# A second node stage on 128 partitions, destination logits from one product per tile, and output in blocks of 128

### What does this kernel compute?

```python
def _L0_gnn_ref(...):
    ...
    ex = jnp.exp(qk - seg_max[row])
    seg_sum = jax.ops.segment_sum(ex, row, num_segments=N)
    alpha = ex / (seg_sum[row] + 1e-16)
    ...
    msg_j = W_v[:, None, :] * h_values[col] @ wvl_w + wvl_b
    msg_j = alpha[:, :, None] * msg_j
    aggr = jax.ops.segment_sum(msg_j, row, num_segments=N).reshape(N, HID)
    out = node_attr @ cen_w + cen_b + aggr
    out = ssp(out) @ out_w + out_b            # ssp(x) = softplus(x) - log 2
    mu = jnp.mean(out, -1, keepdims=True)
    var = jnp.var(out, -1, keepdims=True)
    return (out - mu) / jnp.sqrt(var + 1e-05) * ln_g + ln_b

def _L1_gnn_ref(...):
    feat = (x @ fc_w.T).reshape(n, nh, dh)    # nh = 8 heads, dh = 64
    el = jnp.einsum('nhd,hd->nh', feat, attn_l)
    er = jnp.einsum('nhd,hd->nh', feat, attn_r)
    e = jax.nn.leaky_relu(el[src] + er[dst], NEG_SLOPE)
    ...                                       # softmax of e over the edges of each dst
    msg = alpha[:, :, None] * feat[src]
    rst = jax.ops.segment_sum(msg, dst, num_segments=n)
    ...                                       # batch norm, two dense layers, batch norm

edge_index = jnp.stack([src, dst])
h = jnp.maximum(_layernorm(x, axis=-1), 0.0)
x = x + _L0_gnn_ref(h, edge_index, ...)
h = jnp.maximum(_layernorm(x, axis=-1), 0.0)
x = x + _L1_gnn_ref(h, src, dst, ...)
```

### Which lines change?

The node stage is written anew. Nodes lie on 128 partitions in 25 blocks of 128, in five steps of five blocks. The products take the node data as the stationary side, so that nodes come out on partitions; biases are a further row of the weights beside a row of ones in the data, and the denominators come out of the same product as the sums. Whole arrays are 128 x 1600. Softplus is cut into the five steps, steps are double-buffered in PSUM, and the loops are unrolled. The bf16 parts of the destination logits lie side by side, so that a tile needs one product of 24 columns, and VectorE adds the three parts when it takes the result out of PSUM. The two products that folded 64 partitions to 128 are gone. The output loop has five steps of five blocks of 128. The load of the records sorted by destination (128 x 440 x 34 fp32), in an earlier stage, is issued in two halves by two engines. Tables and tiles of nodes are sized accordingly.

```diff
@@ -752,15 +751,24 @@
             psF = [banks(nc, st2, f"psFS{k}", [P, 4 * P]) for k in (0, 1)]
             s_sd, s_link, s_hi, s_flat, s_copied, s_lines = (
                 sem(k) for k in ("s_sd", "s_linkHS", "s_hiS", "s_flatS", "s_copiedS", "s_linesS"))
+            def sorted_half(engine, k):
+                cut = slice(k * (NT // 2), (k + 1) * (NT // 2))
+                engine.dma_start(sd[:, cut, :], E.sd.rearrange("p (t f) -> p t f", f=E.RD)[:, cut, :]).then_inc(s_sd, 16)
+
             with nc.Block() as block:
                 @block.sync
                 def _(sp):
-                    sp.dma_start(sd[:, :, :], E.sd.rearrange("p (t f) -> p t f", f=E.RD)).then_inc(s_sd, 16)
-                    sp.wait_ge(s_sd, 16)
+                    sorted_half(sp, 0)
+                    sp.wait_ge(s_sd, 32)
                     for k, lines in enumerate((E.line_src, E.line_dst)):
                         sp.wait_ge(s_copied, k + 1)
                         sp.dma_start(lines.rearrange("o (c t) e -> t (o c) e", c=4), flat[:, k]).then_inc(s_lines, 16)
...
@@ -1293,10 +1301,14 @@
 def phase_nodes1(nc, E, a, sem):
+    N, NB = E.N, E.NB2
+    H, H1 = 4, 8
+    V = B + H
+    QB = 5
+    n = NB // QB
+    assert n * QB == NB
+    CW = QB * P
+    full, left = divmod(N, P)
...
+        W = tmp("W", [V, V])
+        cen = tmp("cen", [B + 1, B])
+        outw = tmp("outw", [B + 1, B])
+        outb = tmp("outb", [B + 1, B])
+        lnrow = tmp("lnrow", [P, 2, B])
         fcw = tmp("fcw", [B, H1, B])
         attn = tmp("attn", [H1, 2, B])
         attnT = tmp("attnT", [B, 2, H1])
         WLR = tmp("WLR", [B, 2 * H1])
...
+        r4 = tmp("r4", [P, NB, H])
+        z = tmp("z", [P, NB, B])
+        soft = tmp("soft", [P, NB, B])
+        turned = tmp("turned", [B + 1, 2, CW])
+        s = tmp("s", [P, 2, NB])
+        h1 = tmp("h1", [P, NB, B + 1 + H1])
+        y = tmp("y", [P, NB, B])
+        psN = [pst(f"psN{k}", [P, QB * V]) for k in (0, 1)]
+        psC = pst("psC", [P, 2 * BANK])
+        psT = [pst("psT", [P, 2 * BANK]), psC]
+        psY = [pst("psY", [P, QB * B]), psN[0][:, 0:QB * B]]
+        psE = pst("psE", [P, BANK])
+        psF = [psE[:, 64:64 + QB * 2 * H1], psN[1][:, 0:QB * 2 * H1]]
...
+        loadsA = 2 + H
+        loadsB = 1 + 1 + 2 + 1 + 2
+
+        def blk(c):
+            return slice(c * QB, (c + 1) * QB)
+
+        def lanes(b):
+            return slice(b * P, (b + 1) * P)
+
         with nc.Block() as block:
             @block.sync
             def _(sp):
+                sp.dma_start(cen[0:B, :], a["L0_gnn_cen_w"]).then_inc(s_inA, 16)
+                sp.dma_start(cen[B:B + 1, :], row(a["L0_gnn_cen_b"])).then_inc(s_inA, 16)
                 sp.wait_ge(s_fill, 1)
...
             @block.gpsimd
             def _(pool):
...
+                nc.gpsimd.memset(E.U[B:B + 1, 0:NB * P], 1.0).then_inc(s_one, 1)
+                nc.gpsimd.memset(turned[B:B + 1, :, :], 1.0).then_inc(s_one, 1)
 
             @block.tensor
             def _(pe):
...
+                pe.wait_ge(s_fill, 3)
+                pe.wait_ge(s_one, 2)
+                pe.wait_ge(s_inA, 16 * loadsA)
+                for c in range(n):
+                    if c >= 2:
+                        pe.wait_ge(s_z, c - 1)
+                    for j in range(QB):
+                        b = c * QB + j
+                        nc.tensor.matmul(psN[c % 2][:, j * V:(j + 1) * V], E.acc0[:, lanes(b)], W[:, :], start=True, stop=True)
+                        last = nc.tensor.matmul(psC[:, c % 2 * BANK + j * B:c % 2 * BANK + (j + 1) * B], E.U[0:B + 1, lanes(b)],
+                                                cen[:, :], start=True, stop=True)
+                    last.then_inc(s_A, 1)
+                pe.wait_ge(s_inB, 16 * loadsB)
                 for k in (0, 1):
...
+                    last = nc.tensor.matmul(psE[0:B, k * H1:(k + 1) * H1], attn[:, k], E.ident[0:H1, 0:H1], start=True, stop=True)
                 last.then_inc(s_at, 1)
+                nc.tensor.matmul(psY[0][:, 0:B], E.ones[0:B, :], outw[0:B, :], start=True, stop=True).then_inc(s_b, 1)
                 pe.wait_ge(s_atc, 1)
                 for k in (0, 1):
                     for h in range(H1):
...
+                        last = nc.tensor.matmul(psE[0:B, 32 + k * H1 + h:32 + k * H1 + h + 1], fcw[:, h], attnT[:, k, h:h + 1],
                                                 start=True, stop=True)
                 last.then_inc(s_L, 1)
...
                 pe.wait_ge(s_bc, 1)
...
+                pe.wait_ge(s_z, n)
+
+                def turn(c):
+                    pe.wait_ge(s_ssp, c + 1)
+                    if c >= 2:
+                        pe.wait_ge(s_Tc, c - 1)
+                    for j in range(QB):
+                        last = nc.tensor.transpose(psT[c % 2][0:B, j * P:(j + 1) * P], soft[:, c * QB + j, :], E.ident[:, :])
+                    last.then_inc(s_T, 1)
 
                 def outputs(c):
...
+                    pe.wait_ge(s_Tc, c + 1)
+                    if c >= 2:
+                        pe.wait_ge(s_y, c - 1)
+                    for j in range(QB):
+                        last = nc.tensor.matmul(psY[c % 2][:, j * B:(j + 1) * B], turned[:, c % 2, j * P:(j + 1) * P], outw[:, :],
+                                                start=True, stop=True)
+                    last.then_inc(s_Y, 1)
+
+                turn(0)
+                for c in range(n):
+                    if c + 1 < n:
+                        turn(c + 1)
                     outputs(c)
...
+                pe.wait_ge(s_h, 1)
+                pe.wait_ge(s_w, 1)
+
+                def turn2(c):
+                    if c >= 2:
+                        pe.wait_ge(s_T2c, c - 1)
+                    for j in range(QB):
+                        last = nc.tensor.transpose(psT[c % 2][0:B, j * P:(j + 1) * P], y[:, c * QB + j, :], E.ident[:, :])
+                    last.then_inc(s_T2, 1)
+
+                turn2(0)
+                for c in range(n):
+                    if c + 1 < n:
+                        turn2(c + 1)
+                    pe.wait_ge(s_T2c, c + 1)
+                    if c >= 2:
+                        pe.wait_ge(s_Ec, c)
+                    for j in range(QB):
+                        last = nc.tensor.matmul(psF[c % 2][:, j * 2 * H1:(j + 1) * 2 * H1], turned[0:B, c % 2, j * P:(j + 1) * P],
+                                                WLR[:, :], start=True, stop=True)
                     last.then_inc(s_E, 1)
 
             @block.scalar
             def _(act):
...
+                for c in range(n):
+                    act.wait_ge(s_z, c + 1)
+                    nc.scalar.activation(soft[:, blk(c), :], z[:, blk(c), :], ACT.Abs).then_inc(s_abs, 1)
+                    act.wait_ge(s_abs, c + 1)
+                    nc.scalar.activation(soft[:, blk(c), :], soft[:, blk(c), :], ACT.Exp, scale=-1.0).then_inc(s_exp, 1)
+                act.wait_ge(s_exp, n)
+                for c in range(n):
+                    nc.scalar.activation(soft[:, blk(c), :], soft[:, blk(c), :], ACT.Ln, bias=1.0).then_inc(s_ln, 1)
+
+                def copied(c):
+                    act.wait_ge(s_T, c + 1)
+                    if c >= 2:
+                        act.wait_ge(s_Y, c - 1)
+                    nc.scalar.activation(turned[0:B, c % 2, :], psT[c % 2][0:B, 0:CW], ACT.Copy).then_inc(s_Tc, 1)
+
+                copied(0)
+                for c in range(n):
+                    if c + 1 < n:
+                        copied(c + 1)
+                    act.wait_ge(s_Y, c + 1)
+                    nc.scalar.activation(y[:, blk(c), :], psY[c % 2].rearrange("p (b c) -> p b c", c=B), ACT.Copy).then_inc(s_y, 1)
                 for k in (1, 2):
                     act.wait_ge(s_var, k)
                     nc.scalar.activation(s[:, 1], s[:, 1], ACT.Sqrt).then_inc(s_sd, 1)
...
+                for c in range(n):
+                    act.wait_ge(s_T2, c + 1)
+                    if c >= 2:
+                        act.wait_ge(s_E, c - 1)
+                    nc.scalar.activation(turned[0:B, c % 2, :], psT[c % 2][0:B, 0:CW], ACT.Copy).then_inc(s_T2c, 1)
 
             @block.vector
             def _(dve):
                 link = Link(dve, s_link)
+                nc.vector.memset(W[:, :], 0.0).then_inc(s_fill, 1)
+                nc.vector.memset(E.x1[:, full], 0.0).then_inc(s_fill, 1)
+                nc.vector.memset(E.acc0[:, E.NB * B:], 0.0)
+                dve.wait_ge(s_fill, 2)
+                nc.vector.tensor_copy(W[0:B, 0:B], E.wvl[:, 0:B])
+                nc.vector.tensor_copy(W[B:V, B:V], E.ident[B:V, B:V]).then_inc(s_fill, 1)
                 nc.vector.memset(h1[:, :, B:B + 1], 1.0)
...
+                for c in range(n):
+                    q = blk(c)
+                    at = psN[c % 2].rearrange("p (b c) -> p b c", c=V)
+                    central = psC[:, c % 2 * BANK:c % 2 * BANK + QB * B].rearrange("p (b c) -> p b c", c=B)
+                    dve.wait_ge(s_A, c + 1)
```

(108 more changed lines are left out.)

178 lines of the change are left out of this document (35 added, 143 removed).

### What did one profiled run look like?

How to read it: one execution, slowest core, us unless ns; L and a number is a source line. 1 busy time by engine, 2 the same in 40 slices (tenths; PEclk the granted TensorE clock), 3 DMA queues, 4 the chain that set the end, 5 groups by cost and what they waited for, 6 DMA issues and landing times. The chain is left out here.

```text
span 3229.2 us, 50774 instructions
## 1 busy us (share of the span) xinstructions
PE 2138.4 (66%) x14115; PEld 1469.7 (46%) x14116; DVE 1724.2 (53%) x3728; ACT 556.9 (17%) x1233; POOL 1309.2 (41%) x1330
## 2 busy tenths in 40 slices
PE   7756666661767777737746562677467366978996
PEld 3444333341444444436636332455356355864333
DVE  5666666663566666648866626111665566643001
ACT  4613323320111111113300020000000000012221
POOL 2017777773577777730000000677377760000000
PEclk9975555555686666655559655555555555579997
DMA  9951111112333333325508300544243341210000
GB/s 144 282 134 42 37 40 39 40 39 102 103 100 99 100 99 102 101 85 160 152 32 277 87 0 0 116 122 109 60 103 100 84 87 38 70 40 1 0 0 10
DMA packets 142892, 269.12 MB, mean 83 GB/s; under 512 B 50561, under 2 KB 57481, under 8 KB 142714
## 3 DMA queue, kind: packets, MB, share of 16 engines
q1 hardware_dynamic: 83466, 162.05, 18.0%
q0 software_dynamic: 50944, 90.02, 12.2%
q10 hardware_dynamic: 8432, 16.46, 1.4%
HBM read 176.41 MB, written 93.58 MB: 84 GB/s over the span
## 5 line engine op out<-in xcount | busy, mean ns | idle before, releaser
L1606 POOL DMA_INDIRECT y_g<-table,srcI x440 | 433.7, 986 | 402.8 <-POOLq L2678 220.9
L912 POOL DMA_INDIRECT by_src<-payS,RS_row x440 | 437.0, 993 | 203.6 <-issue 135.5
L2611 POOL DMA_INDIRECT by_dst<-payD,RD_row x416 | 404.0, 971 | 192.5 <-issue 128.1
L1709 PE MATMUL y_ps<-rows,y_val 128*128 x1248 | 285.6, 420 | 56.0 <-DVE y_val L1845 50.8
L1709 PEld LDWEIGHTS y_ps<-rows,y_val 128*128 128x128 f32 x1248 | 272.0, 330 | 91.2 <-issue 91.2
L838 PE MATMUL psKV<-scratch,ohDT 128*128 x1320 | 181.4, 281 | 79.2 <-DVE payS L886 79.2
L1845 DVE SCALAR_TENSOR_TENSOR y_val<-y_nodes,keyD,y_lg 128x128 f32 x624 | 171.5, 346 | 103.0 <-issue 103.0
L1668 PE MATMUL y_psR<-y_er,y_ohT 128*128 x1320 | 172.6, 186 | 62.9 <-DVE y_ohT L1866 60.5
L838 PEld LDWEIGHTS psKV<-scratch,ohDT 128*128 128x128 bf16 x1320 | 136.3, 104 | 140.7 <-issue 105.5
L2047 PE MATMUL d_ps<-d_hn,d_w1T 128*128 128x448 f32 x448 | 183.4, 555 | 17.7 <-ACT d_hn L2092 17.7
L1668 PEld LDWEIGHTS y_psR<-y_er,y_ohT 128*128 128x128 bf16 x1320 | 137.2, 104 | 98.7 <-issue 67.8
(11 more groups left out here) (563 smaller groups left out, 4242.8 us busy)
## 6 DMA issues: line engine op xcount, KB each, us to landing
by_src<-unset POOLq DMA_DIRECT2D x8, 3770.0 KB
l_rows<-by_src SPq DMA_DIRECT2D x58, 520.0 KB, 3.5
a_rows<-by_src SPq DMA_DIRECT2D x58, 520.0 KB, 4.5
rows<-by_dst_h SPq DMA_DIRECT2D x78, 292.0 KB
by_dst_h<-y_g ACTq DMA_DIRECT2D x55, 292.0 KB, 2.3
RS_line<-line_src SPq DMA_DIRECT2D x57, 256.0 KB, 3.4
lineD<-line_dst SPq DMA_DIRECT2D x57, 256.0 KB, 3.4
y_line<-line_dst SPq DMA_DIRECT2D x57, 256.0 KB, 3.2
```

The source lines that it names most:

```text
L912: nc.gpsimd.indirect_dma_start(out=E.ss_rows, out_offset=bass.IndirectOffsetOnAxis(ap=R.row[:, par, j:j + 1], axis=0), in_=pay[:, par, j, ...
L1606: nc.gpsimd.indirect_dma_start(out=g[:, par, j, :], out_offset=None, in_=E.table1, in_offset=bass.IndirectOffsetOnAxis(ap=E.srcI[:, i * GS ...
L1709: nc.tensor.matmul(psA[u][:, bass.ds(at[WIN + j], 1), 0:V], val[:, u, j], rows[:, u, bass.ds(at[j], 1), 0:V], start=False, stop=False)
L2611: nc.gpsimd.indirect_dma_start(out=E.sd_rows, out_offset=bass.IndirectOffsetOnAxis(ap=R.row[:, par, j:j + 1], axis=0), in_=pay[:, par, j, ...
```

### What were the times without the change?

| what | value |
|---|---|
| median of 3 runs | 3230.31 us (3229.1 to 3235.17) |
| profiled execution, its span | 3231.14 us, 3229.2 us |
| PE, DVE, ACT, POOL busy | 2138.4, 1724.2, 556.9, 1309.2 us |
| granted TensorE clock, mean of the span | 0.637 |
| granted clock 1810 to 2015 us; 2070 to 2440 us; 3190 to 3229 us | 0.50; 0.50; 0.58 |
| node stage: first vector instruction, last step's sum, table store issued | 1809.20, 1874.31, 2016.92 us |
| layer 1: first gather, last destination logits, sums of chunk 0, of chunk 1 | 2030.51, 2266.99, 2283.71, 2390.75 us |
| ScalarE takes gather group 19 | 2228.54 us |
| load of the sorted records: issued, to landing | 775.1 us, 20.6 us |
| output loop: first and last residual add | 3202.49, 3225.03 us |

### What did the forecast say?

The prediction counted the unoverlapped node stage in full and took gathers to bound layer 1's chunks: 74 us (node stage) + 48 (stall) + 9 (output loop) = 131 us less, so 3100 us, range 3076 to 3134 us.

### Did it help?

New time over old: 0.9498, so faster.

The kernel after takes 3070.14 us (3067.57 to 3070.75, 4 runs) against 3231.39 us before (3229.1 to 3235.17, 4 runs) on the same chip: ratio 0.9498, 95% interval 0.9482 to 0.9515.

A forecast was written before the change was run, and what follows sets the result against it.

The forecast's parts named there:

- node stage: From 1809.2 us to the table store at 2016.9 us, overlapped by nothing, so its whole length counts; about 74 us less.
- layer 1: Lookup loop done before the first softmax chunk's gathers, so gathers bound the chunks; GpSimd's 48.5 us stall disappears, about 48 us gained.
- loop that writes the output: Output loop at the kernel's end: from seven steps of 3.76 us to five of about 3.4 us, 9 us less.
- earlier start: Node stage: denominator stretch starts some 10 us earlier, as it no longer waits for the attention products.
- ScalarE's functions: Node stage: the single-queue ScalarE functions shrink from 13 to about 5 us.
- layer norms: Node stage: 14 whole-array passes from 3.42 us to 1.75 us each, about 22 us less after an added copy.
- loop of the output product: Node stage: seven steps of 6.56 us lose their bias products; 30 us instead of 46.
- denominator loop: Node stage, 1828.9 to 1874.9 us: loses the 2.94 us reciprocals on 448 columns, becomes TensorE-bound at about 30 us.
- loop of the second layer's logits: Last loop of the node stage, seven times 4.02 us before: stays near 26 us.
- way to a slower kernel: About 3240 us if 128-column fp32 weights double assumed product cost and the faster line slows gathers by a quarter; chance 0.01.
- A group of eight tiles: Layer 1 lookup loop: eight wider products bring a group from 4.25 us to about 2.6 us.
- split load of sorted records: Splitting the 20.6 us load over two queues gives nothing, as it already moves some 370 GB/s.

### Why the forecast had the right direction and was 30 us short

The measured gain of 161 us (3231.39 to 3070.14 us, ratio 0.9498, 0.9482 to 0.9515) has two sources, and the first is the main cause: the node stage, which nothing else overlaps, went from 207.7 to 93.8 us, and the second layer's part (layer 1), from its first gather to the start of its last chunk, went from 652.6 to 604.6 us, 48.0 us less. The loop that writes the output at the end gave 4.5 us, and some 3 us were given back elsewhere.

**The node stage was put at 74 us less and gave 113.9 us: this is the step that failed, and in it the price of TensorE's small fp32 operations.** Its three loops (denominators, output product, logits) were put at 30, 30 and 26 us, 86 us together, and took 18.6, 17.0 and 17.6 us, 53.2 us together. That is 33 of the 40 us by which the stage was put too low. In the first two, 50 operations in 30 us come to 0.6 us each; a product took 0.43 us and a turn (a transpose of 128 nodes by 64 features) 0.21 us. The parts of the sum, forecast and measured:

- The earlier start was right: 10 us less forecast, 11.2 us measured. So were ScalarE's functions (8 us less forecast, 9.2 us measured).
- The layer norms were right in mechanism and nearly in size: 22 us less forecast, 24.3 us measured. A pass over 128 x 1600 took 1.82 us where one over 64 x 3136 took 3.42 us.
- The loop of the output product was put at 30 us and took 17.0 us, from 46.5. The forecast named what the loop loses, the single-row bias product behind each output product, but put the whole loop at only 16 us less. With these alone left out of the kernel before, its loop fell from 46.5 to 19.1 us; with the bias as a product of its own in the kernel after, the stage grew by 20.8 us. Such a pair costs more than two like products: issuing each output product twice cost only 10.7 us. The turns are cheap as they are transposes: with the 50 turns of the stage done as products, the stage grew by 9.7 us.
- The denominator loop was put at 30 us and took 18.6 us, from 46.0. The forecast saw the mechanism: the reciprocals go (2.94 us each, now 0.28 us), and then TensorE sets the pace. With the reciprocals replaced by a cheap pass in the kernel before, the loop lost 10.3 us, and TensorE's work held a step at 4.97 us. The new step is TensorE's ten products of 0.43 us, 4.27 us together, and there are five steps and not seven; the size of that step was missed.
- The loop of the second layer's logits was put at 2 us less and gave 12.3 us. It has five steps and not seven, and a step went from 4.02 to 3.45 us; 26 us for five steps would have been 5.2 us each.

The overlap of steps carries little: with each step's turn behind the products of the step before, the stage was 10.1 us longer. Nor is one product of 128 nodes the best form for TensorE: with each of these products cut into two of 64 nodes, writing to partitions 0 to 63 and 64 to 127, the stage was 19.3 us shorter (74.5 us) and the kernel's ratio 0.9447 (0.9431 to 0.9462). VectorE gained from the 128 partitions by the pass of 1.82 us instead of 3.42 us.

The forecast's way to a slower kernel did not come about in either half: 128-column fp32 weights made a product 0.43 us and not more than the 0.6 us that its sum comes to, and a gather took 0.989 us on GpSimd against 0.986 us before.

**Layer 1 was right in mechanism and size.** The forecast said that the loop that looks up the destination logits would finish early, that gathers would then set the pace, and that the end gets only the 48.5 us for which GpSimd stood still. The loop lost 113 us, layer 1 48.0 us. With the three products for a tile put back alone in the kernel after, the ratio to the kernel before was 0.9634 instead of 0.9498, some 44 us, and the stall came back with 47.9 us. A group of eight tiles was put at 2.6 us and took 2.2 us; as the gathers set the pace, no gain of its own is seen from that.

**The loop that writes the output was put at 9 us less and gave 4.5 us**, a smaller miss, and the other way. A step was put at 3.4 us and took 4.43 us, from 3.76 us: five products of 128 nodes take 2.36 us where seven of 64 nodes took 1.72 us, and ScalarE's pass takes 0.92 us instead of 0.76 us (timelines of TensorE before and after):

```profile
3204.36 1.72 PE L2058 MATMUL d_psZ<-ident,d_yn 64*64 64x64 f32 x14 [2.05 <-ACT d_yn L2103]
```

```profile
3046.34 2.36 PE L2076 MATMUL d_psZ<-ident,d_yn 64*128 64x64 f32 x10 [2.08 <-ACT d_yn L2121]
```

**The split load of sorted records gave nothing, as forecast:** VectorE waited 20.07 us for it, before 19.8 us.

It stays open why a product and a single-row product behind it cost more than two like products. In both kernels where that was seen, successive products differ in their rows (64 and 1), and the second adds to what the first wrote; no run has one without the other.

### What carries over to other kernels?

Price a small fp32 product by a row of the same shape and with the same neighbours, not by one number: here a product cost 0.25 us (64 nodes), 0.43 us (128 nodes) or 0.61 us (128 nodes, beside single-row products). A single-row bias product behind each small product can cost more than the product itself; a row of ones in the data takes it away. Where a faster loop feeds a stage that also waits for transfers, add up when those transfers land: 113 us taken from a loop gave 48 us. And once a stage has moved to 128 partitions for VectorE, try its small products as two of 64 columns, one to each half of the partitions: here that took another 19.3 us from the stage.

### What did the runs show of the hardware that was not expected?

- At a granted clock of 0.50 (1.2 GHz), 14 passes of 64-column fp32 weights with 64 moving columns take 1.73 us, 0.12 us each. With single-row products in between, the same passes start every 0.20 us, in the kernel before. With 128-column weights it is 0.21 us for like products, and 0.31 us with single-row products between them.
- Two products of 64 nodes that write to partitions 0 to 63 and 64 to 127 passed at 0.07 us a pass (20 in 1.34 us), nearly twice as fast as 64-column passes that all write to partitions 0 to 63. The Trainium skill, "TensorEngine Tiling", section "Performance Considerations", recommends two-fold column tiling where the stationary operand has 64 columns; the run with halved products agrees, with 19.3 us less. The Trainium skill, "TensorE: Matmul & The Clock Gate", "Part 3: Packing small matmuls — row/col tiling", says that weight loads overlap running products only where their row groups differ. Here all weights began at row 0, and the pace still nearly doubled when only the written half changed from product to product. The trace gives the pace and not what overlaps in it; for the pace of this form the measurement decides.
- An fp32 transpose of 128 nodes by 64 features is recorded as one pass, five of them in 1.06 us; the product with the identity is two passes, five products in 2.33 us.
